# Attention 3 and 4: all four heads' probability rows turned by VectorE and moved by DMA in two sets, with new orders of three engines

## The diff under test

The first 128 keys of heads 2 and 3 now take the way that heads 0 and 1 took: VectorE turns them in blocks, and DMA brings them home, as a second set with its own semaphores, for steps 0 to 13 of each attention (`LAST_TURNED`; the first set still covers steps 0 to 14). The second set's value products and the rest's stand one step later than before (`values(st - 2, 1)`). The orders of TensorE, VectorE and ScalarE within a step, and the order of the banks, are rewritten. The 32-column products of the last piece of `prep` change their loop order.

```diff
-    LAST_TURNED = NST - 2
+    LAST_TURNED = (NST - 2, NST - 3)
     def by_blocks(st, c):
-        return c < 2 and 0 <= st <= LAST_TURNED
+        return c < 4 and 0 <= st <= LAST_TURNED[c // 2]
...
-                for st in range(LAST_TURNED + 1):
+                def brought(st, j):
                     if st or l > 2:
-                        sp.wait_ge(*moved_blocks(l, st - 1))
-                    for c in range(2):
+                        sp.wait_ge(*moved_blocks(l, st - 1, j))
+                    for c in (2 * j, 2 * j + 1):
                         sp.wait_ge(*turned_blocks(l, st, c))
-                        sp.dma_start(pt_d[c * P:(c + 1) * P, :], pt_b[:, c, :]).then_inc(n_wrote, 16)
-                    sp.wait_ge(*wrote_blocks(l, st))
-                    wait(sp, n_va, sides(l) + 2 * st - 1)
+                        sp.dma_start(pt_d[c * P:(c + 1) * P, :], pt_b[:, c, :]).then_inc(n_wrote[j], 16)
+                    sp.wait_ge(*wrote_blocks(l, st, j))
+                    wait(sp, n_va, sides(l) + 2 * st - 1 + j)
                     for o in range(4):
-                        sp.dma_start(pt_pair[32 * o:32 * o + 32, :, :]...
+                        sp.dma_start(pt_all[32 * o:32 * o + 32, 2 * j:2 * j + 2, :]...
+                for st in range(NST):
+                    for j in range(2):
+                        if by_blocks(st, 2 * j):
+                            brought(st, j)
...
 # ScalarE, one step
+                    step_prep(st, 0)
                     exps(st, 0)
-                    high_out(st - 2, 1)
-                    step_prep(st, 0)
                     exps(st, 1)
-                    step_prep(st, 1)
                     exps(st, 2)
-                    copy_pt(st - 1, 2)
+                    step_prep(st, 1)
+                    high_out(st - 2, 0)
                     exps(st, 3)
+                    step_prep(st, 2)
                     exps(st, 4)
+                    high_out(st - 2, 1)
                     exps(st, 5)
-                    copy_pt(st - 1, 4)
-                    step_prep(st, 2)
                     exps(st, 6)
+                    copy_pt(st - 1, 4)
                     step_prep(st, 3)
                     exps(st, 7)
-                    high_out(st - 1, 0)
...
 # VectorE, one step: after the change
+   maxima 0; prep 0; maxima 1, 2; turn_blocks(st - 1, 2), (st - 1, 3); maxima 3; prep 1;
+   maxima 4; low_out(st - 2, 0); prep 2; maxima 5, 6; low_out(st - 2, 1); maxima 7;
+   turn_blocks(st, 0), (st, 1); prep 3; add_up(st - 2)
...
 # TensorE, one step
+                    step_prep(st, 0)
                     scores(st, 0)
-                    transposes(st - 1, 1)
-                    step_prep(st, 0)
                     scores(st, 1)
-                    step_prep(st, 1)
                     scores(st, 2)
-                    transposes(st - 1, 2)
+                    values(st - 2, 1)
+                    step_prep(st, 1)
                     scores(st, 3)
-                    transposes(st - 1, 3)
+                    rest_values(st - 2)
                     scores(st, 4)
+                    step_prep(st, 2)
+                    transposes(st - 1, 4)
+                    step_prep(st, 3)
                     scores(st, 5)
-                    project(st - 2)
-                    transposes(st - 1, 4)
-                    step_prep(st, 2)
                     scores(st, 6)
-                    step_prep(st, 3)
                     scores(st, 7)
                     values(st - 1, 0)
-                    values(st - 1, 1)
-                    rest_values(st - 1)
+                    project(st - 2)
...
-                    for h in range(4):
-                        for b in range(B):
+                    for b in range(B):
+                        for h in range(4):
                             last = mm(ps[32 * h:32 * h + 32, bank, b * 64:(b + 1) * 64], ...
```

More of the change, by code:

```diff
@@ L73, in xattn_moe_stack @@
     PRIOR = (None, None, 7, 8)
-    SPOT = (0, 2, 3, 4, 5, 6, 7, 8, 9, 10, 11, 12, 13)
+    SPOT = {0: 0, 2: 1, 3: 4, 4: 5, 5: 6, 6: 7, 7: 8, 8: 9, 9: 10, 10: 11, 11: 2, 12: 3, 13: 12}
     ORDER = [(g, b) for g in range(2) for b in range(B)] + [(2, 0), (2, 1), (3, 0), (3, 1), (2, 2), (3, 2), (2, 3), (3, 3)]
@@ L99, in spot @@
             def spot(k):
-                return [("prep", st // B + 1, SPOT.index(4 * (st % B) + k))] if B <= st < NST - B and 4 * (st % B) + k in SPOT else []
+                return [("prep", st // B + 1, SPOT[4 * (st % B) + k])] if B <= st < NST - B and 4 * (st % B) + k in SPOT else []
             def behind(at):
@@ L108, in ring @@
             late, later = 0 < st, 2 <= st
-            names += turned(st - 1, 1) * late + spot(0) + spot(1) + behind("A") + [("pt", st - 1, 2)] * late
-            names += [("pt", st - 1, 3)] * late + [("y", st - 2)] * later + [("pt", st - 1, 4)] * late + spot(2) + behind("C")
-            names += spot(3) + behind("D") + turned(st, 0)
+            names += spot(0) + behind("A") * (st < B) + spot(1) + behind("A") * (st >= B)
+            names += (turned(st - 1, 2) + turned(st - 1, 3)) * late + spot(2) + [("pt", st - 1, 4)] * late + spot(3)
+            names += behind("C") + [("y", st - 2)] * later + behind("D") + turned(st, 0)
         names += ENDING[l]
@@ L341, in xattn_moe_stack @@
         w2_s = [over(f"w2_s{u}", [P, 4, D], F32, w1_at + 4096 + 2048 * u)[0] for u in range(2)]
-        pt_b = over("pt_b", [P, 2, S], F32, w1_at)[0]
-        pt_pair = over("pt_pair", [P, 2, S], F32, pt_at)[0]
+        pt_b = over("pt_b", [P, 4, S], F32, w1_at)[0]
+        pt_all = over("pt_all", [P, 4, S], F32, pt_at)[0]
         x_hi, x_lo = q_s[:, 0, :], q_s[:, 1, :]
@@ L521, in xattn_moe_stack @@
         n_fin = sem("n_fin")
-        n_turn, n_wrote, n_moved = s_h, s_g, s_yp
+        n_turn, n_wrote, n_moved = (s_h, s_ga), (s_g, s_hd), (s_yp, s_y)
         ROUTE_V = ("gr", 0), ("d", 0), ("oh", 0), ("kr", 0), ("place", 0), ("gr", 1), ("d", 1), ("oh", 1), ("kr", 1), ("place", 1), ("gr", 2), ("d", 2), \
@@ L558, in sides, with sets_before, wrote_blocks, moved_blocks @@
             return (0, 0, NST, 3 * NST)[l]
+        def sets_before(l, st, j):
+            return (l - 2) * (LAST_TURNED[j] + 1) + st
         def turned_blocks(l, st, c):
[L562 to L570, removed]
+            return n_turn[c // 2], 2 * NRUN + 2 * sets_before(l, st, c // 2) + c % 2 + 1
+        def wrote_blocks(l, st, j):
+            return n_wrote[j], 2 * NRUN + 32 * (sets_before(l, st, j) + 1)
+        def moved_blocks(l, st, j):
+            return n_moved[j], NRUN + 64 * (sets_before(l, st, j) + 1)
         def outs(l):
@@ L659, in xattn_moe_stack @@
         xq_d = [nc.dram_tensor(f"xq_d{l}", [EMPTY + RUN, XC], F32, kind="Internal").ap() for l in REGION]
-        pt_d = nc.dram_tensor("pt_d", [2 * P, S], F32, kind="Internal").ap()
+        pt_d = nc.dram_tensor("pt_d", [4 * P, S], F32, kind="Internal").ap()
         yq_d = nc.dram_tensor("yq_d", [SPARE + NRUN * RUN, D], F32, kind="Internal").ap()
@@ L736, in blocks_home @@
             def blocks_home(l, between):
-                for st in range(LAST_TURNED + 1):
+                def brought(st, j):
                     if st or l > 2:
-                        sp.wait_ge(*moved_blocks(l, st - 1))
-                    for c in range(2):
+                        sp.wait_ge(*moved_blocks(l, st - 1, j))
+                    for c in (2 * j, 2 * j + 1):
                         sp.wait_ge(*turned_blocks(l, st, c))
-                        sp.dma_start(pt_d[c * P:(c + 1) * P, :], pt_b[:, c, :]).then_inc(n_wrote, 16)
-                    sp.wait_ge(*wrote_blocks(l, st))
-                    wait(sp, n_va, sides(l) + 2 * st - 1)
+                        sp.dma_start(pt_d[c * P:(c + 1) * P, :], pt_b[:, c, :]).then_inc(n_wrote[j], 16)
+                    sp.wait_ge(*wrote_blocks(l, st, j))
+                    wait(sp, n_va, sides(l) + 2 * st - 1 + j)
                     for o in range(4):
-                        sp.dma_start(pt_pair[32 * o:32 * o + 32, :, :].rearrange("k c (a q) -> k (c a) q", q=P),
-                                     pt_d[:, o * P:(o + 1) * P].rearrange("(a k) q -> k a q", k=32)).then_inc(n_moved, 16)
+                        sp.dma_start(pt_all[32 * o:32 * o + 32, 2 * j:2 * j + 2, :].rearrange("k c (a q) -> k (c a) q", q=P),
+                                     pt_d[2 * j * P:(2 * j + 2) * P, o * P:(o + 1) * P].rearrange("(a k) q -> k a q", k=32)).then_inc(n_moved[j], 16)
+                for st in range(NST):
+                    for j in range(2):
+                        if by_blocks(st, 2 * j):
+                            brought(st, j)
                     if st in between:
@@ L1355, in step_prep @@
                     if B <= st < NST - B and 4 * (st % B) + k in SPOT:
-                        prep(l, st // B + 1, SPOT.index(4 * (st % B) + k))
+                        prep(l, st // B + 1, SPOT[4 * (st % B) + k])
                 def exps(st, m):
@@ L1413, in heads @@
```

(83 more changed lines are left out.)

## The program it belongs to

```python
q = (xn @ w_q).reshape(B, SQ, 16, 64);  k, v = ...   # from the context, 154 keys
scores = jnp.einsum('bqhd,bkhd->bhqk', q * SCALE, k)
attn = jax.nn.softmax(scores, axis=-1)
out = jnp.einsum('bhqk,bkhd->bqhd', attn, v).reshape(B, SQ, 1024)
x = x + out @ w_out        # the third adds a bias and a gate
```

## Baseline

| | before |
|---|---|
| time, median of 3 | 1214.63 us (1213.32 to 1218.47) |
| profiled execution: time / span | 1212.92 / 1211.2 us |
| granted TensorE clock, mean over the span | 0.924 of full |
| PE busy, share of span | 1032.4 us, 85% |
| DVE, ACT, POOL busy | 725.1 (60%), 628.7 (52%), 572.9 us (47%) |
| chain that ended last | PE 59%, DVE 15%, issue 7%, ACT 7% |

### One profiled run, no edit

The page is one execution under the profiler, slowest core; times in us unless marked ns, Lnnn a source line. Parts: engine busy times, 40 slices in busy tenths (PEclk is TensorE's granted clock), DMA queues, the critical chain, the costliest instruction groups (busy, mean ns, idle before and its releaser), DMA issues.

```text
span 1211.2 us, 21865 instructions
## 1 busy us (share of the span) xinstructions
PE 1032.4 (85%) x6575; PEld 781.2 (65%) x6575; DVE 725.1 (60%) x2474; ACT 628.7 (52%) x2087; POOL 572.9 (47%) x926
## 2 busy tenths in 40 slices
PE   4988999868889988979999987677689999986995
PEld 3865788735556666856666665566566676654994
DVE  5565354476776773286777875322877777862444
ACT  2244233347778824458777773223387778741231
POOL 5222665343000142557555556456475556655452
PEclk9987999989999998979999997798889999987998
DMA  3003556597800124023223311354332323204676
GB/s 64 13 27 96 173 165 207 167 162 315 311 2 1 35 63 137 36 75 121 81 80 115 110 54 38 91 168 142 92 118 76 105 71 103 73 29 117 205 210 186
DMA packets 157284, 134.30 MB, mean 111 GB/s; under 512 B 20907, under 2 KB 131171, under 8 KB 157168
## 3 DMA queue, kind: packets, MB, share of 16 engines
q1 hardware_dynamic: 146560, 114.18, 32.1%
q0 software_dynamic: 8448, 17.20, 4.3%
q10 hardware_dynamic: 2160, 1.53, 0.5%
HBM read 80.77 MB, written 52.08 MB: 110 GB/s over the span
## 4 chain that ended last, share of the span: by engine, by line
PE 59%; DVE 15%; issue 7%; ACT 7%; DMA 4%; another core or an unknown queue 3%; POOL 3%; SPq 2%; ACTq 0%; DVEq 0%; POOLq 0%
PE ps L2829 5%; PE ps L3043 4%; PE ps L2831 4%; PE ps L2921 4%; PE ps L2830 4%; PE ps L2934 4%; PE ps L3025 3%; PE ps L3571 3%; PE ps L3575 3%; ACT ex L1365 3%; PE ps L3224 2%; PE ps L3057 2%; PE ps L3584 2%; DVE ln_st L1770 2%
## 5 line engine op out<-in xcount | busy, mean ns | idle before, releaser
L1365 ACT ACTIVATE ex<-ps,nmx 128x154 f32<-128x154 f32 x512 | 194.8, 392 | 82.8 <-DVE nmx L2320 81.3
L1127 POOL TENSOR_TENSOR pp<-ex,rc 128x256 f32<-128x256 f32 x256 | 158.2, 618 | 144.9 <-DVE rc L2325 144.2
L2320 DVE TENSOR_REDUCE nmx<-ps 128x2 f32<-128x308 f32 x256 | 118.2, 464 | 50.9 <-PE ps L2831 50.0
L2829 PE MATMUL ps<-kp,q_s 128*128 128x308 f32 x256 | 99.4, 388 | 24.9 <-ACT ex L1365 22.4
L964 POOL DMA_INDIRECT yq_d<-yq,ids_q x78 | 74.9, 960 | 75.5 <-DVE yq L2072 56.1
L1365 ACT ACTIVATION_READ_ACCUMULATOR ex<-ps,nmx 128x1 f32 x512 | 104.7, 204 | 0.0
L1482 ACT ACTIVATE pe<-ps,nmx 128x154 f32<-128x154 f32 x256 | 85.0, 395 | 31.8 <-DVE nmx L2203 30.7
L2829 PEld LDWEIGHTS ps<-kp,q_s 128*128 128x128 f32 x256 | 51.0, 199 | 57.6 <-ACT ex L1365 31.1
L2830 PE MATMUL ps<-kp,q_s 128*128 128x308 f32 x256 | 81.6, 319 | 0.0
L2831 PE MATMUL ps<-kp,q_s 128*128 128x308 f32 x256 | 81.5, 318 | 0.0
L934 POOL TENSOR_TENSOR ln_r<-ln_v,mhalf 128x4 f32<-128x4 f32 x32 | 32.7, 1023 | 100.1 <-DVE ln_v L1778 82.7
(11 more groups left out here) (484 smaller groups left out, 2853.9 us busy)
## 6 DMA issues: line engine op xcount, KB each, us to landing
w_r<-in_L_ffn_W SPq DMA_DIRECT2D x69, 256.0 KB
xq_d<-blankq SPq DMA_DIRECT2D x4, 4160.0 KB, 23.9
pt_d<-pt_b SPq DMA_DIRECT2D x60, 256.0 KB, 2.0
pt_pair<-pt_d SPq DMA_DIRECT2D x120, 128.0 KB, 2.9
w_q<-in_L_ffn_W SPq DMA_DIRECT2D x46, 256.0 KB
w_q<-in_L_ffn_w SPq DMA_DIRECT2D x46, 128.0 KB
xq<-xq_d SPq DMA_DIRECT2D x24, 130.0 KB
w_s<-in_L_ffn_W SPq DMA_DIRECT2D x8, 256.0 KB
```

The costliest lines, as they stand in the source:

```text
L1127: pool.tensor_tensor(pp[st % 2][:, m % 4, 2 * j:2 * j + 2, :], w[:, :, 0:P], r.broadcast_to([P, 2, P]), ALU.mult)
L1365: ins = act.activation(ex[:, tt % NEX, j, :], ps[:, tt % 3, j * SK:(j + 1) * SK], ACT.Exp, bias=nmx8[:, tt % 8, j:j + 1], accum_out=sm8[:, ...
L2320: dve.tensor_reduce(nmx8[:, tt % 8, :], ps[:, tt % 3, 0:2 * SK].rearrange("p (h s) -> p h s", h=2), AX.X, ALU.max, negate=True).then_inc(n ...
L2829: mm(bank, w[0], x[0], start=first, stop=False)
```

## Forecast, written ahead of the run

The prediction took TensorE's work to bound the changed attention steps: 24.6 us saved there, half let go to VectorE's extra work, 14 us taken as staying. It gave 1200 us, range 1182 to 1222 us, with 0.66 for faster.

## Measured

Slower: a run takes 1.1% more time than it did.

| | before | after |
|---|---|---|
| time, median | 1215.07 us (10 runs) | 1230.61 us (8 runs, 1222.87 to 1232.95) |
| ratio, 95% interval | | 1.0112 (1.0087 to 1.0137) |
| profiled execution: time / span | 1212.92 / 1211.2 us | 1233.39 / 1231.7 us |

What follows compares the result with a forecast made beforehand.

Steps and rivals of the forecast that it cites:

- 24.6 us saved on TensorE: In both attentions, two sets of four transposes leave TensorE in 28 steps, 0.88 us a step, 24.6 us in all.
- TensorE sets the pace: In the changed attention steps, the chain of waits from 600 to 634 us lies on TensorE's products for about three quarters.
- the new orders: Rewritten engine orders: no cost of their own; looser outputs and the preparation's other loop order were included in the 14 us.
- the looser place of the outputs: Later-standing outputs in the attention steps: counted, without a separate size, within the 14 us of gain that stays.
- The price of the second set: SyncE's queue: a set holds it 4.9 us, two take 9.7 us of an 11.7 us step, before raw weights and landing.
- The rival of the forecast: SyncE's queue: second set 1.3 us late in 28 steps, TensorE waits 36 us, kernel near 1226 us; slower had chance 0.22.
- VectorE's 0.72 us a step: VectorE trades a 0.67 us copy for two 0.70 us turns; partly between maxima and exponentials, half the gain given back.

## Review

### Why the prediction was wrong

The forecast was 1200 us, with 1182 to 1222 us as the range, from 24.6 us saved on TensorE less some given back; measured were 1230.61 us, 1.0112 of the time before. The main cause of the loss is SyncE's queue: it stands still for the landing of each write, and with two sets a step it has hardly any time left. With the second set's moves freed of that wait, the time was 1.0014. The gain that should have paid for the queue came out neither in the old orders of the engines, where it was nothing, nor in the new ones, where the ends of the two attentions took it.

- *The step that failed: TensorE sets the pace, so 0.88 us a step less for it is 24.6 us less in all, of which 14 us stay.* The chain lay on TensorE's products for three quarters, and that was read as TensorE's load. It was not. With the transposes and copies of heads 2 and 3 taken out of the old kernel and nothing put in their place, the time was 1.0069 of before, and with the transposes alone cut to a quarter 1.0086. TensorE's idle time before the score products rose from 19.3 to 45.4 us in the first of these runs: what it saved it spent waiting for ScalarE's exponentials to free a bank. With the transposes cut to a quarter, about 0.66 us less for TensorE in a step, the 21 of 30 steps that ran at full clock before and after the cut took the same time within 0.03 us; without transposes and copies 19 such steps were 0.13 us shorter on average, not 0.88. In the old orders the sum should have had about 0 us there, not 14.
- *The term that was put at nothing: the new orders.* With the second set's moves freed of the landing, the stretches from the first to the last score product took 372.8 us for 382.6 before in the profiled executions, so here some 10 us came out (378.0 us with the second set's DMA left out, 368.8 us with its turns left out as well; one execution each). But the ends of the two attentions, from the last score product to the last product of the projection, took 50.2 us for 39.8. Every profiled kernel with the new orders has 46.5 to 50.2 us there, with one set or two, and every one with the old orders 38.2 to 40.5. So the whole came out even: 0.9994 with the second set's DMA left out, 0.9986 with its turns left out as well. The forecast counted the looser place of the outputs in its 14 us at no price.
- *Part of the saved work turns into a loss through the clock.* In the old kernel TensorE was granted full speed (2.4 GHz) in every 10 us stretch between 550 and 710 us. With the transposes and copies out, it had 0.83 in 580 to 590 us and 0.66 in 630 to 640 us, that is part of these at 1.2 GHz, after idle gaps of 1.7 us at 577.9 and 630.7 us. The longest gaps in 560 to 700 us before are 1.0 us, and the clock stayed; but in the fourth attention before, it was 0.83 in 920 to 930 and in 970 to 980 us, after gaps of 1.0 us too, so the length of a gap alone doesn't tell. The steps in which the clock fell are where these two kernels lose: five steps without transposes and copies (1.3 to 2.5 us each, at 0.80 to 0.89), three with a quarter of the transposes (1.6 to 2.7 us each), all of them at full clock before.
- *The price of the second set was named, and held too unlikely.* The rival of the forecast was that two sets fill SyncE's queue, the second lands 1.3 us late in 28 steps, TensorE waits 36 us, and the kernel ends near 1226 us, with 0.22 for slower. That SyncE's queue is the price is right, with two corrections. A set holds the queue for 5.4 to 5.7 us, not 4.9: its write is issued right behind the four moves of the set before and lands in 3.0 us (median) in place of 2.0. And the loss isn't the second set's own late arrival: with all its transfers kept, but not awaited by TensorE, the time was still 1.0120. What it hits is the first set, which waits behind it: the idle time of the value products for DMA, over matmuls and weight loads, was 27.2 us there, and 7.3 us with the second set's transfers left out, when the time was 0.9994. That 1226 us lies near the measured time is luck: it sets 36 us of waiting against 24.6 us of gain, and measured were about 13 us against none.
- *It is the standing still, not the traffic.* With the second set's moves reading rows that need no landing, same bytes and same number of transfers, the time was 1.0014 in place of 1.0120. That is about 13 us by the ratios (10 us by the medians), nearly the whole loss. The Trainium skill, in "DMA: Bandwidth & Descriptors", section "Anatomy of one DMA — SWDGE (gpsimd) path", says that a wait on a semaphore happens on the sequencer that issues the transfer, before it dispatches; the section is about transfers that GpSimd issues, and for SyncE's the trace agrees, with 149 us that SyncE waited for its own writes, 49.6 us before.
- *VectorE's 0.72 us a step, for which half of the gain was let go,* cost nothing that can be measured: 0.9994 with the turns, 0.9986 without, within each other's intervals.
- *The projection's place* is a part of what the new orders cost. It stands right behind the value products and waits there for the low half of its inputs, 23.7 us of idle TensorE in two attentions (none before): after each of its 23 waits it starts 0.10 us after VectorE's end of that half, and six of the seven waits of over 2 us lie in the last steps and the ends. Moved two score tiles later, the kernel took 1.0061 in place of 1.0112, and a part of the gain went at once into waiting for DMA. When the second set cost no DMA, this idle time was there as well (23.6 us) and the kernel was as fast as before; so it isn't what makes the change a loss. It may be what keeps the new orders from a gain: the later projection together with moves that need no landing was not run.

The Trainium skill, in "Perfetto Trace Analysis", section "Identifying the Most-Contended Engine", warns that the busy share of matmuls is no good measure of how close a kernel is to its roofline. No run here measures that distance; what this case shows is that the share didn't say what the work was worth either. It was 92% and 93% in the two attentions before and 87% in both without the transposes and copies, and the time did not fall.

Open is which link of the round from scores over maxima and exponentials to the free bank sets the floor of a step; only that TensorE's transposes don't, at full clock and in the old orders, was shown. Open is also why the stretch between the two attentions is 7 us longer in the profiled execution after than in the one before (133.8 for 126.8 us): it is 128.6 to 133.4 us in the profiles of the eight experiments, and the experts that lie in it are the same in all. A second set on another queue was not tried.

### What to carry to other kernels

A chain that lies mostly on one engine doesn't say that this engine's load sets the pace: cut that work away in a run whose output doesn't matter, before building something to replace it, and compare the steps at the same granted clock. A queue that writes, waits for the landing and reads back has an occupancy like an engine, issue and standing still together; add it up for one period (here 2 x 5.6 us in a step of about 12 us) and count what comes behind it on the same queue as late. Where a second such chain is wanted, let it not wait on the queue that the first one needs. New orders have a price at the end of a loop that its steps don't show.

### What the runs showed of the hardware

Taking work from TensorE made a kernel slower: with three quarters of two groups of transposes left out in 28 steps the time was 1.0086 of before, and the mean granted clock in the two attentions was 0.93 and 0.93 for 0.96 and 0.94; steps at full clock in both took the same time within 0.03 us. The first 256 KB write of a set landed 2.9 us after its issue (median of 37) in the changed kernel where it was issued within 0.3 us behind four moves of 128 KB on the same queue, and 2.05 us (median of 30) in the kernel before, where the queue was free.
